# A two-layer cross-attention kernel: the maxima's transfer on another queue, stacking a step earlier, loops written out

### What does this kernel compute?

```python
# layer 0
q = heads(x @ W_q); k = heads(text @ W_k); v = heads(text @ W_v)      # text: 60 tokens
probs = softmax(q @ k.T * D**-0.5);  text_out = probs @ v
k_ip, v_ip = heads(ip @ W_k_ip), heads(ip @ W_v_ip)                   # ip: 4 tokens
qsem = l2norm(probs @ text)                                           # per head and token
fused = q @ k_ip.T * D**-0.5 + 0.5 * (qsem @ l2norm(ip).T)
ip_out = softmax(fused) * fside @ v_ip
x = (text_out + ip_out) @ W_out + b_out + x
# layer 1: plain attention, as the kernel computes it over all 64 tokens with W_k, W_v
...
x = softmax(q @ k.T * D**-0.5) @ v @ Wo.T + bo + x
```

### What was edited?

1. `stack_maxima` moves from SyncE's table to ScalarE's: directly behind `mtev`, ScalarE waits for its own eviction and issues the transfer on its own DMA queue.
2. SyncE's table has keys ahead of queries in every phase; both now also wait until the transposed scores of the block that used the slot before are done. The store of a group comes one step later, ahead of the keys.
3. In layer 1 the parts of queries and keys are made one step earlier than before (distance 5 in place of 4 for queries, 4 in place of 3 for keys, 5 in place of 4 for the key mask). Step 16 is the crossing and makes two groups' queries; there is one such step where there were two. Key parts `kp` have two buffers, with a semaphore each for the stacking (`k_stacked`).
4. TensorE's table in layer 1 has another order: the scores first with two groups of `st` between them, the value-weight product `vk` early, and `mt`, `q` ahead of `zt`. ScalarE, VectorE and GpSimd have their layer 1 tables in matching order; VectorE takes all maxima and `neg` before `on`.
5. The loops are written out: `At`, `LOOPS`, `settle` and all register expressions go, and every wait is on a constant.
6. The context `ca` for the key projection lies in the second half of the tile `pt` of the exponentials, and `exp` of group 1 waits for its readers. The last phase is split in two, without instructions that would have no group.

The core of the diff (the rest replaces `a.n(m, c)` by `m * g + c` and the like):

```diff
-PHASES = (-1, 0, B, B + 2, N_G)
+PHASES = (-1, 0, B, B + 1, N_G, N_G + 1)
 PE_STEP: ...
-     ("st", 0, 4), ("zt", -2, 0), ("mt", 1, 0), ("vk", 1, 0), ("pv", 0, 1), ("y", -2, 0), ("pv", 0, 2)],
-    [("sc", 1, 0), ("sc", 1, 1), ("sc", 1, 2), ("st", 0, 0), ("st", 0, 1), ("ot", -1, 0), ("vw", -1, 0),
-     ("sc", 1, 3), ("sc", 1, 4), ("st", 0, 2), ("st", 0, 3), ("q", 4, 0), ("ot", -1, 1), ("st", 0, 4),
-     ("pv", 0, 0), ("zt", -2, 0), ("pv", 0, 1), ("mt", 1, 0), ("vk", 1, 0), ("y", -2, 0), ("pv", 0, 2)],
+     ("st", 0, 4), ("mt", 1, 0), ("zt", -2, 0), ("q", 5, 0), ("vk", 1, 0), ("pv", 0, 1), ("y", -2, 0), ("pv", 0, 2)],
+    [("sc", 1, 0), ("sc", 1, 1), ("st", 0, 0), ("st", 0, 1), ("sc", 1, 2), ("sc", 1, 3), ("sc", 1, 4), ("st", 0, 2),
+     ("ot", -1, 0), ("vk", 1, 0), ("st", 0, 3), ("ot", -1, 1), ("st", 0, 4), ("pv", 0, 0), ("mt", 1, 0), ("q", 5, 0),
+     ("zt", -2, 0), ("pv", 0, 1), ("y", -2, 0), ("pv", 0, 2)],
 ACT_STEP: ...
-     ("mtev", 1, 0), ("qm", 4, 0), ("ztev", -2, 0), ("kh", 3, 0), ("km", 3, 0), ("rsq", -1, 0), ("otev", 0, 0)],
-    [("exp", 0, 0), ("exp", 0, 1), ("exp", 0, 2), ("exp", 0, 3), ("qh", 4, 0), ("kh", 3, 0), ("exp", 0, 4),
-     ("ztev", -2, 0), ("mtev", 1, 0), ("qm", 4, 0), ("otev", 0, 0), ("km", 3, 0), ("rsq", -1, 0), ("ipe", -2, 0)],
+     ("mtev", 1, 0), ("mtd", 1, 0), ("qm", 4, 0), ("ztev", -2, 0), ("kh", 4, 0), ("qh", 5, 0), ("rsq", -1, 0),
+     ("km", 4, 0), ("qm", 5, 0), ("otev", 0, 0)],
+    [("exp", 0, 0), ("exp", 0, 1), ("ipe", -2, 0), ("exp", 0, 2), ("exp", 0, 3), ("kh", 4, 0), ("exp", 0, 4),
+     ("mtev", 1, 0), ("mtd", 1, 0), ("km", 4, 0), ("qh", 5, 0), ("ztev", -2, 0), ("qm", 5, 0), ("otev", 0, 0)],
 POOL_STEP: ...
-    [("ipd", -2, 0), ("ipz", -2, 0), ("ql", 4, 0), ("kr", 3, 0), ("ipb", -1, 0), ("vpb", 0, 0), ("kl", 3, 0),
-     ("kmask", 4, 0)],
+    [("ipd", -2, 0), ("ipz", -2, 0), ("kmask", 4, 0), ("ql", 4, 0), ("kr", 4, 0), ("ipb", -1, 0), ("kl", 4, 0),
+     ("ql", 5, 0)],
+    [("ipd", -2, 0), ("ipz", -2, 0), ("kr", 4, 0), ("kl", 4, 0), ("kmask", 5, 0), ("ql", 5, 0)],
 SP_STEP: ...
-    [("cwd", 2, 0), ("outd", -2, 0), ("mtd", 1, 0), ("qd", 4, 0), ("kd", 3, 0)],
-    [("mtd", 1, 0), ("qd", 4, 0), ("cwd", 2, 0), ("kd", 3, 0), ("outd", -2, 0)],
-    [("cwd", 2, 0), ("mtd", 1, 0), ("qd", 4, 0), ("outd", -2, 0), ("kd", 3, 0)],
+    [("cwd", 2, 0), ("kd", 3, 0), ("qd", 4, 0)],
+    [("cwd", 2, 0), ("kd", 3, 0), ("qd", 4, 0)],
+    [("cwd", 2, 0), ("outd", -3, 0), ("kd", 3, 0), ("qd", 4, 0)],
-LOOPS = {4: 2, B + 2: 2}
-        ca = sb("ca", [128, KE, B * T])
+        ca = pt[:, 1, 0:KE * B * T // S, :].rearrange(...)
-        kp = sb("kp", [HC, 3, 2, 2, 128], BF16)
+        kp = sb("kp", [HC, 2, 3, 2, 2, 128], BF16)
             def stack_keys(g, _):
                 slot = g // 2 % 2
+                need(sp, st_ps, 5 * (g // 2 * 2 - 2))
                 for part, made in enumerate((k_h, k_m, k_l)):
                     ...
             def kh(g, _):
-                need(act, k_stacked, a.block(16 * len(K_PARTS), 0))
+                need(act, k_stacked[g // 2 % 2], 16 * len(K_PARTS) * (g // 4))
+            def stack_maxima(g, _):                       # in ScalarE's program
+                act.wait_ge(mt_sb, g + 1)
+                slot, b2 = g // 2 % 2, g % 2
+                act.dma_start(qs[KR:KM, slot, :, b2 * S:(b2 + 1) * S], mt[:, b2, :]).then_inc(m_stacked[b2], 16)
```

More of the change, by code:

```diff
@@ L50 @@
 Z1 = IP_ROW + H * N_IP
-STEPS_UNROLLED = 4
 WARM_UP = 4
@@ L83, in constants @@
     return c, rows.astype(bf16), np.eye(128).astype(bf16)
[L86 to L115, removed]
 def need(eng, sem, n):
-    if not isinstance(n, int) or n > 0:
+    if n > 0:
         eng.wait_ge(sem, n)
-def fixed(eng, v):
-    return v if isinstance(v, int) else eng.snap(v)
-PHASES = (-1, 0, B, B + 2, N_G)
+PHASES = (-1, 0, B, B + 1, N_G, N_G + 1)
 PE_STEP = [
@@ L348, in consumed @@
             if what == "vk":
[L349 to L364, removed]
-            return bank
@@ L367, in run @@
[L367 to L386, removed]
+                return (gram_made if g < B else v_made), g + 1
@@ new lines, in consumed, with bank_of, claim_bank, run @@
+            return {"mt": mt_sb, "zt": zt_sb, "vw": wz_made, "y": y_sb}[what], g + 1
+        def bank_of(what, g, k):
+            return plan[what, g, k][0]
+        def claim_bank(pe, what, g, k):
+            bank, before = plan[what, g, k]
+            if before:
+                pe.wait_ge(*consumed(before))
+            return bank
+        def run(steps, stages):
+            for t in range(FIRST_STEP, LAST_STEP + 1):
+                for what, d, k in stages_of(steps, t):
+                    stages[what](t + d, k)
@@ L461, in load_late, with load_context @@
                 sp.dma_start(x[:, :, 4 * S:], xT[:, :, 4 * S:]).then_inc(x_in[2], 16)
-            def load_context(a, _):
-                n = a.base % 2
-                dst, src, first = ((cw[:, n, :, 0:M2[0] + T], ctx0, 0) if a.layer == 0
+            def load_context(g, _):
+                n = g % 2
+                dst, src, first = ((cw[:, n, :, 0:M2[0] + T], ctx0, 0) if g // B == 0
                                    else (cw1[:, n, :, :], ctx1, B))
-                batch = fixed(sp, a.n(1, -first))
-                need(sp, vk_ps, a.n(1, -1))
+                batch = g - first
+                need(sp, vk_ps, g - 1)
@@ L481, in stack_keys @@
                 for part, made in enumerate((k_h, k_m, k_l)):
-                    sp.wait_ge(made, a.block(1, 1))
+                    sp.wait_ge(made, g // 2 + 1)
                     for j in [j for j, p in enumerate(K_PARTS) if p == part]:
-                        sp.dma_start(ks[a.layer][16 * j:16 * j + 16, slot, :, :, :], kp[:, part]).then_inc(k_stacked, 16)
-            def stack_queries(a, _):
-                slot = a.base // 2 % 2
+                        sp.dma_start(ks[g // B][16 * j:16 * j + 16, slot, :, :, :], kp[:, slot, part]).then_inc(k_stacked[slot], 16)
@@ L499, in _ @@
-            run(SP_STEP, {"late": load_late, "cwd": load_context, "outd": store, "kd": stack_keys, "qd": stack_queries,
-                          "mtd": stack_maxima})(sp)
+                        sp.dma_start(qs[16 * j:16 * j + 16, slot, :, :], qp[:, g // 2 % 2, part]).then_inc(q_stacked[slot], 16)
+            run(SP_STEP, {"late": load_late, "cwd": load_context, "outd": store, "kd": stack_keys, "qd": stack_queries})
             sp.wait_ge(out_done, 16 * B)
@@ L641, in pv @@
                 for pair in group(grp):
-                    last = nc.tensor.matmul(out_of(pair), vb[a.layer][:, a.base % 2, pair, :],
-                                            pt[0:m, a.base % 2, pair, :], start=(grp != 1),
-                                            stop=(a.layer == 1 or grp == 2), skip_group_check=True)
-                if grp == 2 and a.layer == 0:
+                    last = nc.tensor.matmul(out_of(pair), vb[g // B][:, g % 2, pair, :],
+                                            pt[0:m, g % 2, pair, :], start=(grp != 1),
+                                            stop=(g // B == 1 or grp == 2), skip_group_check=True)
```

529 lines of the change are left out of this document (265 added, 264 removed), and 4 rows, old and new, of tables (PE_STEP, SP_STEP).

### Where does the old version spend its time?

The page is one execution under the profiler, slowest core; times in us unless marked ns, Lnnn a source line. Parts: engine busy times, 40 slices in busy tenths (PEclk is TensorE's granted clock), DMA queues, the critical chain, the costliest instruction groups (busy, mean ns, idle before and its releaser), DMA issues.

```text
span 504.8 us, 10041 instructions
## 1 busy us (share of the span) xinstructions
PE 466.4 (92%) x3100; PEld 251.3 (50%) x3100; DVE 312.9 (62%) x1002; ACT 216.1 (43%) x463; POOL 162.2 (32%) x331
## 2 busy tenths in 40 slices
PE   7968898989999999999999999889898989897996
PEld 3323345445555555545545555445454554544553
DVE  2343686768776887679776877655575644444442
ACT  2413243343443534534434345555564635343351
POOL 0200242553355534544456335522321212120000
PEclk9976998999999999999999999999999987878699
DMA  9995709027055090360821806392938553728011
GB/s 202 135 203 110 99 1 135 17 43 94 19 79 73 2 133 17 56 85 9 108 44 35 96 13 87 47 123 47 143 70 122 72 94 54 115 35 133 3 28 40
DMA packets 33197, 38.15 MB, mean 76 GB/s; under 512 B 4984, under 2 KB 24488, under 8 KB 33000
## 3 DMA queue, kind: packets, MB, share of 16 engines
q1 hardware_dynamic: 32616, 36.63, 48.6%
q10 hardware_dynamic: 544, 1.05, 0.7%
HBM read 10.80 MB, written 2.62 MB: 27 GB/s over the span
## 4 chain that ended last, share of the span: by engine, by line
PE 68%; DMA 14%; SPq 6%; ACT 4%; issue 4%; DVE 2%; POOL 1%; ACTq 0%; DVEq 0%
PE ps L509 21%; PE ps L616 14%; PE ps L606 8%; DMA qs<-mt 8%; PE ps L643 8%; PE ps L581 7%; PE ps L690 5%; DMA ks<-kp 3%; PE ps L702 3%; SPq L492 3%; SPq L484 2%; PE ps L658 2%; DMA qs<-qp 2%; DMA cst<-in_consts 2%; ACT mt L814 1%
## 5 line engine op out<-in xcount | busy, mean ns | idle before, releaser
L798 ACT ACTIVATE pt<-ps 120x512 f32<-120x512 f32 (+1 forms) x160 | 90.4, 595 | 111.3 <-PE ps L606 110.2
L898 DVE TENSOR_REDUCE mx<-ps 128x8 f32<-128x480 f32 (+3 forms) x192 | 106.3, 578 | 14.4 <-PE ps L581 14.4
L616 PE MATMUL ps<-pt,gram 120*120 120x512 f32 x160 | 81.1, 604 | 0.7 <-ACT pt L798 0.7
L427 POOL TENSOR_TENSOR qp<-qr,qp 80x512 bf16<-80x512 f32 x28 | 32.3, 1153 | 143.2 <-ACT qp L782 143.2
L606 PE MATMUL ps<-qs,ks 100*120 100x256 bf16 (+1 forms) x320 | 62.5, 291 | 8.7 <-DMA qs<-mt 6.3
L581 PE MATMUL ps<-ks,qs 96*128 96x128 bf16 x640 | 54.9, 226 | 16.4 <-issue 5.6
L509 PE MATMUL ps<-x,wq 80*80 80x512 f32 (+1 forms) x128 | 68.2, 660 | 1.7 <-ACT mt L814 0.9
L974 DVE SCALAR_TENSOR_TENSOR x<-ps,bo,x 80x256 f32<-80x256 f32 (+1 forms) x64 | 27.9, 475 | 64.9 <-PE ps L509 64.9
L581 PEld LDWEIGHTS ps<-ks,qs 96*128 96x128 bf16 x640 | 41.8, 100 | 51.0 <-issue 31.8
L643 PE MATMUL ps<-pt,vb 120*32 120x256 f32 (+1 forms) x640 | 62.8, 406 | 0.0
L862 DVE TENSOR_TENSOR wt<-ps,pt 120x512 f32<-120x512 f32 x80 | 55.1, 689 | 6.9 <-PE ps L616 3.6
(11 more groups left out here) (99 smaller groups left out, 609.0 us busy)
## 6 DMA issues: line engine op xcount, KB each, us to landing
qs<-qp SPq DMA_DIRECT2D x96, 160.0 KB, 5.6
ks<-kp SPq DMA_DIRECT2D x96, 80.0 KB, 6.3
cw<-in_ctx SPq DMA_DIRECT2D x16, 184.0 KB, 3.9
out_T<-x SPq DMA_DIRECT2D x16, 160.0 KB, 2.9
cw<-in_ctx SPq DMA_DIRECT2D x16, 128.0 KB, 4.0
x<-in_xT SPq DMA_DIRECT2D x1, 1920.0 KB, 15.1
ca<-in_ctxT ACTq DMA_DIRECT2D x2, 512.0 KB, 6.8
x<-in_xT SPq DMA_DIRECT2D x2, 320.0 KB, 8.4
```

The source lines that it names most:

```text
L427: tt(qp[:, a.ring, 2, half, :], qr[:, :], qp[:, a.ring, 1, half, :], ALU.subtract).then_inc(q_l, 1)
L616: nc.tensor.matmul(ps[0:M2[0], 4 + (a.base + c) % 2, :], gram[:, a.base % 2, :], pt[0:M2[0], a.base % 2, 2 * c:2 * c + 2, :].rearrange("p ...
L798: nc.scalar.activation(pt[0:m, a.base % 2, 2 * c:2 * c + 2, :].rearrange("p a b -> p (a b)"), ps[0:m, 2 + (a.base + c) % 2, :], ACT.Exp, s ...
L898: nc.vector.tensor_reduce(mx[:, tile, p0:p0 + np_, :], o[:, :, 0:2 * nt].rearrange("p a (h t) -> p a h t", t=nt), AX_X, ALU.max).then_inc( ...
```

### How fast was the old version?

| | |
|---|---|
| median of three runs | 505.76 us |
| profiled execution, own time | 506.65 us |
| its span, first to last instruction | 504.8 us |
| mean granted TensorE clock | 0.948 |
| TensorE busy (matmul) | 466.4 us, 92% |
| VectorE / ScalarE / GpSimd busy | 62% / 43% / 32% |
| DMA moved | 38.15 MB, 76 GB/s over the span |

### What did the forecast say?

The prediction gave TensorE 68% of the chain of waits, with late key transfers and clock falls in layer 1; terms -2.4 - 23.4 + 3.1 + 2.5 = -20.2 us took 506.65 to 486.4, stated as 486, range 478 to 498.

### What happened to the run time?

The edit saved 3.7% of the run time.

The changed kernel takes **488.5 us** (median of 4 executions, 487.02 to 492.11) against 507.19 for the kernel before in the same comparison (505.06 to 511.26). The ratio is 0.963, with a 95% interval of 0.955 to 0.972: faster. The profiled execution is one of 488.5 us (span 486.6), against 506.65 (span 504.8); the difference of 18.15 us is the one that is taken apart here.

What follows compares the result with a forecast made beforehand.

Steps and rivals of the forecast that it cites:

- Layer 1: Steps 18 to 29: the five late starts go, 144.6 us becomes 121.2; -23.4 us (-28.9 to -16.9).
- about 2.5 us to spare: Layer 1: burst plus landing, 13.4 us from 4.2 us in, ends near 17.6, before two steps of over 20 us.
- Maxima's transfer: Maxima's DMA on ScalarE's queue: 0 us expected, bounds 0 and 22, latency kept at 2.6 us.
- The cover named: Layer 0, odd steps: GpSimd's last key part holds SyncE, so the heavy query transfers follow behind the maxima.
- the 4 us named as a sign of being wrong: A maxima transfer taking over 4 us would show the forecast wrong.
- Loops: Loops written out: entry costs at step 4 (1.02 us) and step 18 (1.43 us) go; -2.4 us (0 to -3).
- Change of layers and clock: Steps 16 and 17: GpSimd's softmax difference comes later, +3.1 us (0 to 5); possible clock fall in step 17, +2.5 us.
- The toss-up: Step 17: whether TensorE's idle pieces up to 1.7 us bring a clock fall costing up to 5.6 us; 2.5 taken.
- Rival (a): Maxima on their own queue wait behind the burst on the same engines: 55 us slower, 541 us; chance 0.07.
- Rival (b): Clock keeps falling through small idle times and step 17: three falls give 501 us, two give 495; chance 0.18.
- (c): Layer 1: the burst moves but its end does not, 144.6 us stay; 507 us; chance 0.13.
- (d): Nothing idles: steps at their lower bounds and no clock fall; 475 us or a few more; chance 0.06.

Runs made afterwards that it cites:

- e5: e4 with layer 1's value-weight product vk moved between the value product and the output product, VectorE's copy behind the query remainder: 482.87 us, ratio 0.9535.
- e6: e2 with keys ahead of queries in layer 0, parts still at the old distance: 482.82 us, ratio 0.9537.
- e2: e1 with the maxima's transfer on ScalarE's queue and stacking waiting for the transposed scores; parts at the old distance, queries first: 492.88 us, ratio 0.972.
- e3: The changed kernel with the maxima's transfer back on SyncE's queue, ahead of keys and queries: 495.3 us, ratio 0.975.
- e7: The changed kernel with queries ahead of keys in layer 0 only: 497.49 us, ratio 0.980.
- e1: The kernel before with its loops written out and nothing else: 506.03 us.
- e4: The changed kernel with the crossing reordered: image-prompt scores of batch 15 before the key remainder, that block's middle and low parts in step 17: 485.68 us, ratio 0.9585.

### Why was the prediction right?

The forecast of 486 us, from 486.4 for the profiled execution, came 2.1 us below that execution's 488.5. The mechanism was there: the burst begins earlier, and the late starts and the falls of the clock behind them go. That the sum is so close is in part luck, as the terms missed by +1.8 us (layer 1), -2.2 (maxima), +1.1 (loops), -0.4 (crossing) and +1.7 (start and end). Term by term:

- **Layer 1** (-23.4): -21.6. Nine steps with a query product are 10.45 us each, taken at 10.5, and with the handover through ScalarE that was given as the reason; e5, which removes it, takes 0.17 us of the 0.4 that lie between this and e6's 10.05, so the size is right and the reason less than half of it. The last three are 9.22, 9.78 and 9.87 us, taken at 8.9: without a query product the output product waits 0.66 us for its eviction. The step that was too small is "about 2.5 us to spare": from first issue to last landing the bursts of steps 19 to 27 took 14.3 to 15.2 us, their slack was 2.4 to 1.5 us, and the last block had none. There two steps without query product last 19.0 us, while the burst began at 434.18, 4.2 us in, and landed 14.7 us later, 13.4 being taken.
- **Which edit does it.** The prediction put this term down to "keys ahead of queries, parts one step earlier, two key buffers". The end of it is right, the cause is half right: e2 and e6 show that taking the maxima out of SyncE's queue is enough, for which the prediction had booked nothing; e3 shows that the other edits without it give 16.7 us. Beside the new queue the earlier parts spare layer 1 the collision of e6 (10.45 in every step instead of 10.05 and 11.29 by turns), and that is worth next to nothing in the sum.
- **Maxima's transfer** (0, bounds 0 and 22): -2.2 in layer 0, a gain that I had not bounded. The cover named (GpSimd's low key part holds SyncE until the maxima have left) is real: without it, e7 pays 1.1 to 1.2 us in seven steps. ScalarE's issues cost nothing. The 2.6 us of latency hold in layer 0 and in the odd steps of layer 1; in even steps from 20 on the transfer took 4.2 to 5.5 us, over the 4 us named as a sign of being wrong, which cost 0.58 us once.
- **Loops** (-2.4): step 3 lost 1.3 us, and the entry's 1.4 us in step 17 cannot show behind the crossing; e1 shows both gone.
- **Change of layers and clock** (+3.1 and +2.5): steps 15 to 17 grew by 5.2 us, after a loop entry of 1.4 us that went, so about 6.6 against 5.6. The toss-up fell to the bad side: a clock fall of 10.2 us at half speed costs up to 5.1 us, taken as 2.5. That leaves some 1.5 us for the delay, taken as 3.1: GpSimd's difference came 2.0 us later in its step, and TensorE idled 1.96 us there, not 4. That these two add up is luck. e4 moves that work, and its step 17 is 4.35 us shorter, by the clock alone.
- **Start and end** (nothing): +0.7 and +1.0. At the end the output product's wait for its eviction stands again (0.66 us), and one of 0.90 us for the exponentials stands where one of 0.40 us for an eviction stood.

The toss-up rested on two waits of the earlier trace rows. Two more late starts of the kernel before (timeline of TensorE) belonged to it:

```profile
410.33 0.84 PE L581 MATMUL ps<-ks,qs 96*128 96x128 bf16 x12 [1.75 <-DMA ks<-kp]
...
437.81 0.83 PE L581 MATMUL ps<-ks,qs 96*128 96x128 bf16 x12 [2.22 <-issue]
```

The mean clock of the steps that begin there is 0.66 and 0.65. So it fell behind waits of 1.75 and 2.22 us, not only near 3.38; and in e1 it fell behind one of 1.50 us (362.77) and held behind one of 1.52 (390.85). The length of the wait alone does not settle it.

Rival (a) had the right mechanism, and e2 and e7 show its size: TensorE waits 1.0 to 1.2 us. By the landings, the maxima came in behind all query transfers that were issued ahead of them: one in layer 0 (e2, e7), three in layer 1 (e2, e6), six in even steps of the kernel after. The price was too high because it took a whole burst as issued ahead, where SyncE still waited for the later parts. Rival (b) had one fall in place of three. Rivals (c) and (d) fell: the burst's end moved, and something still idles.

The rule that was weighed, of the Trainium skill (DMA: Bandwidth & Descriptors, section "Issuing engines are not separate DMA queues"), is borne out in its first half as far as it goes: the queues share the engines, since transfers on SyncE's queue slow the maxima on ScalarE's (3.5 us in e2's odd steps of layer 0, 2.4 to 2.5 in its even ones); that they interleave, these landings do not show. Its second half, that issuing from several engines saves the issuing time alone, does not hold here, because SyncE's queue also carried a wait: by it the result would have been near 499, and it was 488.5, or 492.88 with this edit and written-out loops alone.

### What carries over to other kernels?

A queue's program is a list of waits in order; a small transfer that waits for a late result holds up all that could have gone before it, so give it to a queue of its own, and then look at what now runs beside it: here the pair's order (e6 against e2) was worth 10 us. Count a late start at its idle time and at the clock that falls behind it: from e1 to e2, in the twelve steps of layer 1, 5.7 and 16.8 us. Where layers of different kind meet, list each engine's order for those steps by itself: they cost 5 us here, within three steps.

The best version that was run is e6 (482.82 us) with e5 (482.87) beside it; e5's step with e6's crossing was not tried, nor the earlier parts without TensorE's new order. Why the clock's falls in the start differ (the scores of step 3 come at 98.64 us in the kernel after and at 100.87 in e4, with the same start) stays open.

### What did the runs show of the hardware?

A 20 KB transfer took 2.4 to 2.5 us alone (layer 0 of the kernel after), and 2.6 to 2.8 with transfers of 160 KB (e1) or 80 KB (e3) issued right behind it on the same queue. On a queue of its own it took 3.5 to 3.6 us with one 160 KB transfer issued 0.5 us ahead on the other queue (layer 0 of e2 and e7), 4.3 to 4.4 with three begun 2.3 us ahead (layer 1 of e2 and e6), and 4.2 to 5.5 with six begun 6.2 to 7.5 us ahead (even steps 20 to 28 of the kernel after). In all of the last three cases it landed behind every transfer that had been issued ahead of it; the forecast had taken 2.6 us for all.
